# Score and output products of head pairs on array halves, with a reordered loop body

## The diff under test

Score products are issued for two units together: matmuls of partitions 0 to 63 and of 64 to 127 alternate and write two banks. Output products alternate in the same way between output partitions 0 to 63 and 64 to 127 of one bank. A pair now belongs to one tile and one half of the heads, with the tiles alternating. The projections are issued in another order, the queues of all engines in the body are reordered, the probabilities have four slots, the scaling of an expert pair's weights moves from GpSimdE to ScalarE, the counting for the routing takes another bank, part of the routing moves on to the next body, and the last group's rows are normalised and split tile by tile. VectorE's and ScalarE's bodies, reordered to match, are left out of the diff below.

```diff
-        arena = sb("arena", [P, 4 * DI + 6 * HU * R + 4 * HU * R + 2 * KI * N2], F16)
...
+        arena = sb("arena", [P, 4 * DI + 8 * HU * R + 4 * HU * R + 2 * KI * N2], F16)
...
+        ORDER = (0, 4, 1, 5, 2, 6, 8, 3, 7, 10, 9, 11)
+        POS = {n: k for k, n in enumerate(ORDER)}
+
+        def proj_bank(n):
+
+            return proj_ps[1 if n == 11 else POS[n] % 2]
+
+        def sh_bank(j):
+            return proj_ps[(11 + j) % 2]
...
-            def scores(g, u):
-                t, half, par = u // 4, u // 2 % 2, u % 2
-                if u == 0:
-                    pe.wait_ge(proj_lo, done(12, g, 7))
-                if not (isinstance(g, int) and g == 0 and u < 2):
-                    pe.wait_ge(exp_done, done(8, g, u - 2))
-                bk = score_ps[u % 2]
-                rows = slice(64 * par, 64 * par + 64)
-                pe.matmul(bk[0:R, 0:HU * R], maskl[rows, :], maskr[rows, :], start=True, stop=False)
+            def score_pair(g, w):
+
+                t, half = w % 2, w // 2
+                pe.wait_ge(proj_lo, done(12, g, POS[5] if half == 0 else POS[7]))
+                if not (isinstance(g, int) and g == 0 and w == 0):
+                    pe.wait_ge(exp_done, done(8, g, 2 * w - 1))
+                ts = slice(t * R, (t + 1) * R)
+                rows = [slice(64 * par, 64 * par + 64) for par in range(2)]
+                for par in range(2):
+                    pe.matmul(score_ps[par][0:R, 0:HU * R], maskl[rows[par], :], maskr[rows[par], :], start=True, stop=False)
                 for j in range(HU):
                     ch = 4 * half + j
-                    ts = slice(t * R, (t + 1) * R)
-                    ins = mm3(bk[0:R, j * R:(j + 1) * R],
-                              (qk[rows, 0, ch, ts], qk[rows, 1, ch, ts]),
-                              (qk[rows, 0, KI + ch, ts], qk[rows, 1, KI + ch, ts]), False, j == HU - 1)
-                ins.then_inc(scores_ready, 1)
-
-            def turn_probs(g, u):
+                    for n, (l, r) in enumerate(((0, 0), (0, 1), (1, 0))):
+                        for par in range(2):
+                            ins = pe.matmul(score_ps[par][0:R, j * R:(j + 1) * R], qk[rows[par], l, ch, ts],
+                                            qk[rows[par], r, KI + ch, ts], start=False, stop=j == HU - 1 and n == 2)
+                            if j == HU - 1 and n == 2:
+                                ins.then_inc(scores_ready, 1)
+
+            def turn_probs(g, u, later=False):
                 pe.wait_ge(probs_ready, done(8, g, u))
                 if not (isinstance(g, int) and g == 0 and u == 0):
                     pe.wait_ge(pt_lo, done(8, g, u - 1))
+                if later:
+                    pe.wait_ge(counted, g - 1)
                 for j in range(HU):
-                    ins = pe.transpose(pt_ps[0:R, j * R:(j + 1) * R], probs[0:R, u % 3, j, :], ident[0:R, 0:R])
+                    ins = pe.transpose(pt_ps[0:R, j * R:(j + 1) * R], probs[0:R, u % 4, j, :], ident[0:R, 0:R])
                 ins.then_inc(pt_ready, 1)
 
-            def attend(g, u):
-                t, half, par = u // 4, u // 2 % 2, u % 2
-                if u in (0, 4):
-                    pe.wait_ge(proj_lo, done(12, g, 9 + u // 2))
-                pe.wait_ge(pt_lo, done(8, g, u))
-                if par == 0 and not (isinstance(g, int) and g == 0 and u == 0):
-                    pe.wait_ge(ot_lo, done(4, g, u // 2 - 1))
+            def attend_pair(g, w):
+
+                t, half = w % 2, w // 2
+                pe.wait_ge(proj_lo, done(12, g, POS[8 + 2 * t + half]))
+                pe.wait_ge(pt_lo, done(8, g, 2 * w + 1))
+                if not (isinstance(g, int) and g == 0 and w == 0):
+                    pe.wait_ge(ot_lo, done(4, g, w - 1))
                 for j in range(HU):
-                    h = 2 * (4 * half + j) + par
-                    hs = slice(h * DH, (h + 1) * DH)
-                    ins = mm3(o_ps[64 * par:64 * par + 64, j * R:(j + 1) * R],
-                              (vv[0:R, 0, t, hs], vv[0:R, 1, t, hs]),
-                              (pt[0:R, u % 2, 0, j, :], pt[0:R, u % 2, 1, j, :]), True, True)
+                    for n, (l, r) in enumerate(((0, 0), (0, 1), (1, 0))):
+                        for par in range(2):
+                            h = 2 * (4 * half + j) + par
+                            hs = slice(h * DH, (h + 1) * DH)
+                            ins = pe.matmul(o_ps[64 * par:64 * par + 64, j * R:(j + 1) * R], vv[0:R, l, t, hs],
+                                            pt[0:R, par, r, j, :], start=n == 0, stop=n == 2)
                 ins.then_inc(pv_ready, 1)
...
             def count(g, last=False):
 
                 pe.wait_ge(route, NRT * g + CHOSEN)
                 if not last:
-                    pe.wait_ge(back_out, done(6, g, 4))
-                bk = score_ps[0] if last else back_ps
+                    pe.wait_ge(pt_lo, done(8, g + 1, 7))
+                bk = score_ps[0] if last else pt_ps
...
             def body(g, first, second, last):
+                later = not first and not second
+                project(g, 0)
                 if not first:
                     turn_probs(g - 1, 6)
-                    attend(g - 1, 5)
-                project(g, 0)
+                project(g, 4)
                 project(g, 1)
                 if not first:
                     turn_probs(g - 1, 7)
-                    attend(g - 1, 6)
-                if not first and not second:
+                project(g, 5)
+                if not first:
+                    attend_pair(g - 1, 3)
+
+                score_pair(g, 0)
+                if not first:
+                    out_proj(g - 1, 0)
+                if not last:
+                    turn_pixels(g + 1, 0, 0)
+                project(g, 2)
+                project(g, 6)
+                if later:
                     count(g - 2)
-                project(g, 2)
+                if not last:
+                    turn_pixels(g + 1, 0, 1)
+
+                score_pair(g, 1)
+                if not last:
+                    turn_pixels(g + 1, 1, 0)
+                turn_probs(g, 0, later)
+                project(g, 8)
+                if not last:
+                    turn_pixels(g + 1, 1, 1)
+                turn_probs(g, 1)
+                if not first:
+                    out_proj(g - 1, 1)
+                if not last:
+                    embed(g + 1, 0)
+                attend_pair(g, 0)
+                if not last:
+                    embed(g + 1, 1)
                 project(g, 3)
-                if not first:
-                    attend(g - 1, 7)
-                for s in range(4, 6):
-                    project(g, s)
-                if not first:
-                    out_proj(g - 1, 0)
-                if not last:
-                    turn_pixels(g + 1, 0, 0)
-                project(g, 6)
-                if not last:
-                    turn_pixels(g + 1, 0, 1)
-                if not first:
-                    out_proj(g - 1, 1)
-                if not last:
-                    turn_pixels(g + 1, 1, 0)
                 project(g, 7)
-                if not last:
-                    turn_pixels(g + 1, 1, 1)
-                project(g, 8)
-                if not last:
-                    embed(g + 1, 0)
-                scores(g, 0)
+
+                score_pair(g, 2)
+                turn_probs(g, 2)
+                project(g, 10)
+                turn_probs(g, 3)
+                if not first:
+                    turn_xf(g - 1)
                 project(g, 9)
-                scores(g, 1)
-                if not last:
-                    embed(g + 1, 1)
-                if not first:
-                    turn_xf(g - 1)
-                for s in range(2, UNITS):
-                    scores(g, s)
-                    turn_probs(g, s - 2)
-                    if s >= 3:
-                        attend(g, s - 3)
-                    if s == 2 and not first:
-                        gate(g - 1)
-                    if s in (2, 3) and not first:
-                        pe.wait_ge(proj_lo, done(12, g, 6 + s))
-                        shared_hidden(g - 1, s - 2)
-                    if s in (4, 5):
-                        project(g, 6 + s)
-                    if s == 6 and not last:
-                        turn_rows(g + 1)
-                    if s == 7 and not first:
-                        shared_down(g - 1)
+                attend_pair(g, 1)
+                if not first:
+                    gate(g - 1)
+                    pe.wait_ge(proj_lo, done(12, g, 9))
+                    shared_hidden(g - 1, 0)
+
+                score_pair(g, 3)
+                turn_probs(g, 4)
+                if not first:
+                    pe.wait_ge(proj_lo, done(12, g, 10))
+                    shared_hidden(g - 1, 1)
+                turn_probs(g, 5)
+                project(g, 11)
+                attend_pair(g, 2)
```

(278 more changed lines are left out.)

259 lines of the change are left out of this document (119 added, 140 removed).

## The computation

```python
h = tok(x)                                  # (64, 37, 256)
q, k, v = split(rms_norm(layernorm(h)) @ w_qkv)
attn = softmax((q * 64 ** -0.5) @ k.T)      # per image and head, 37 x 37
h = h + (attn @ v) @ w_out
xf = layernorm(h)
weights, idx = gate(xf)                     # two experts of 16 for each row
h = h + sum(weights * expert[idx](xf)) + shared(xf)
```

## The kernel as it stood

| what | value |
|---|---|
| time, median of 3 runs | 855.41 us (854.17 to 857.9) |
| profiled execution, time and span | 857.24 us and 855.4 us |
| busy in the span: TensorE, VectorE, ScalarE, GpSimdE | 681.6, 536.0, 428.4, 347.5 us |
| turn of the normalised rows (line 587), first and last of 11 x 4 | 49.3 and 588.1 us |
| ScalarE, one exponential of 111x111 and the read of its sum (line 842) | 357 and 210 ns |
| stretch from 660 to 700 us (last group, routing): TensorE, VectorE busy | 16.5 and 16.3 us |

### Its profile

One profiled execution on the slowest core, in us unless ns is written; L12 is line 12 of the kernel. 1 busy time (PEld: TensorE's weight loads), 2 busy tenths in 40 slices (PEclk: granted clock), 3 DMA queues, 4 the chain that ended last, 5 costly groups with the idle time before them and its releaser, 6 DMA issues.

```text
span 855.4 us, 20235 instructions
## 1 busy us (share of the span) xinstructions
PE 681.6 (80%) x6685; PEld 565.1 (66%) x6685; DVE 536.0 (63%) x1738; ACT 428.4 (50%) x1350; POOL 347.5 (41%) x451
## 2 busy tenths in 40 slices
PE   1447899999999999999999988999896369999000
PEld 1336688877877878787787777887775257776000
DVE  2555657857769596785776948769473534455333
ACT  2324647556566474665556637557462046665000
POOL 0120436284373754728437356253424200000675
PEclk9868899997999999999799999999988579999555
DMA  6331011110111101111011120010021335443454
GB/s 187 98 93 32 1 38 33 39 54 2 46 44 36 53 0 50 39 37 53 0 43 47 31 59 0 2 23 2 23 87 41 92 112 152 151 149 121 120 152 128
DMA packets 48812, 52.81 MB, mean 62 GB/s; under 512 B 10741, under 2 KB 43018, under 8 KB 48630
## 3 DMA queue, kind: packets, MB, share of 16 engines
q1 hardware_dynamic: 26342, 33.13, 12.3%
q0 software_dynamic: 9856, 10.86, 5.0%
q10 hardware_dynamic: 12560, 8.13, 3.2%
HBM read 35.28 MB, written 16.73 MB: 61 GB/s over the span
## 4 chain that ended last, share of the span: by engine, by line
PE 28%; POOL 26%; issue 25%; DVE 10%; DMA 6%; ACT 3%; ACTq 1%; SPq 1%; POOLq 1%; DVEq 0%
POOL arena L1685 5%; PE proj L489 5%; POOL xe_rows L1758 4%; POOL pair L1764 3%; PE proj L491 3%; PE proj L490 3%; DMA arena<-y_rows,slots 3%; POOL arena L1823 2%; PE front L489 2%; POOL w L1771 2%; PE back L489 2%; PE ptps L547 2%; PE score L759 2%; DMA bs2row<-in_L_ffn_bs_dram 1%; PE back L490 1%
## 5 line engine op out<-in xcount | busy, mean ns | idle before, releaser
L1685 POOL TENSOR_TENSOR arena<-arena,rinv 111x444 f32<-111x444 f32 x88 | 81.4, 925 | 149.3 <-DVE rinv L1075 149.3
L842 ACT ACTIVATE arena<-score,negmax 111x111 f32<-111x111 f32 x352 | 119.3, 357 | 42.8 <-DVE negmax L1070 42.4
L489 PE MATMUL proj<-xnt,wqkv 128*128 128x222 f16 x352 | 93.8, 266 | 3.5 <-DVE qk L1060 1.9
L1823 POOL DMA_INDIRECT arena<-y_rows,slots x44 | 41.9, 952 | 127.9 <-issue 123.6
L491 PE MATMUL proj<-xnt,wqkv 128*128 128x222 f16 x352 | 93.0, 264 | 0.0
L490 PE MATMUL proj<-xnt,wqkv 128*128 128x222 f16 x352 | 92.9, 264 | 0.0
L1060 DVE SCALAR_TENSOR_TENSOR qk<-proj,qk 128x444 f16<-128x444 f32 x88 | 53.9, 614 | 51.3 <-ACT qk L831 51.3
L831 ACT ACTIVATE qk<-proj 128x444 f16<-128x444 f32 x88 | 47.3, 538 | 67.5 <-PE proj L491 66.4
L842 ACT ACTIVATION_READ_ACCUMULATOR arena<-score,negmax 111x1 f32 x352 | 74.0, 210 | 0.0
L849 ACT ACTIVATE arena<-ptps 111x444 f16<-111x444 f32 x88 | 48.0, 546 | 48.1 <-PE ptps L547 47.5
L1758 POOL DMA_INDIRECT xe_rows<-xfh,slot_now x44 | 60.6, 1377 | 20.0 <-issue 20.0
(11 more groups left out here) (264 smaller groups left out, 2389.9 us busy)
## 6 DMA issues: line engine op xcount, KB each, us to landing
xin<-in_x_dram SPq DMA_DIRECT2D x22, 324.0 KB
xin<-xe_rows SPq DMA_DIRECT2D x54, 128.0 KB, 2.1
y_rows<-arena SPq DMA_DIRECT2D x54, 128.0 KB, 1.7
pair<-in_L_ffn_We_dram ACTq DMA_DIRECT2D x24, 256.0 KB, 3.4
hrows<-in_L_attn_w_qkv_dram SPq DMA_DIRECT2D x4, 768.0 KB, 7.4
out_dram<-hrows SPq DMA_DIRECT2D x30, 72.0 KB
wqkv<-in_L_ffn_be_dram SPq DMA_DIRECT2D x1, 2048.0 KB, 7.3
xe_rows<-zeros SPq DMA_DIRECT2D x9, 128.0 KB, 5.4
```

The source lines that it names most:

```text
L489: pe.matmul(dst, lh[0], rh[0], start=first, stop=False, **kw)
L842: ins = nc.scalar.activation(probs[0:R, u % 3, j, :], score_ps[u % 2][0:R, j * R:(j + 1) * R], ACT.Exp, bias=negmax[0:R, u, j:j + 1], accu ...
L1685: Q.tensor_tensor(probs[0:R, u % 3], probs[0:R, u % 3], rinv[0:R, u, :].unsqueeze(2).to_broadcast([R, HU, R]), ALU.mult).then_inc(probs_re ...
L1823: Q.indirect_dma_start(ypick[:, n % PICKS, :], None, y_dram, bass.IndirectOffsetOnAxis(slots[:, t, c:c + 1], 0)).then_inc(pick_in[n % PICK ...
```

## On the chip

The kernel now needs 6.7% more time.

The changed kernel takes 912.43 us (912.0 to 914.05) against 855.37 us for the kernel before: the ratio is 1.0666, with a 95% interval of 1.0639 to 1.0694. It is 57 us slower. The profiled execution took 912.27 us with a span of 910.5 us.

What follows compares the result with a forecast made beforehand. TensorE was taken to set the loop's pace. 4 us spared less 0.8 us net waits gave 3.2 us per body, 35 us in eleven, plus 3 us in the tail: 855 - 38 = 817 us, range 785 to 849.

Steps and rivals of the forecast that it cites:

- TensorE is spared at most 5.9 us per body; 4 were counted.: Score and output products, masks in the loop: two array halves at once save 5.9 us per body; 4 us counted.
- The doubt whether weight loads would prevent the overlap: Paired products: 16-column products are also spaced 50 ns, so weight loads or issue may set the spacing.
- What TensorE is spared shortens a body until something else binds.: Loop: TensorE, busy 95.7 and 95.0 of 100 us, sets the pace, so its spared time shortens each 53.9 us body.
- The new waits cost 0.8 us per body net of what the shorter GpSimdE queue gives.: Loop bodies: new waits, set against VectorE's shorter wait for GpSimdE's row scale, charged at 0.8 us per body net.
- The two named: Score pairs need both earlier exponentials, about 4.5 us of ScalarE; only the shared down-projection precedes the next body's first projection.
- GpSimdE's pair scaling moves to ScalarE, which has room.: Expert-pair scaling leaves GpSimdE's queue, easing VectorE's row-scale wait of 8.4 us in three bodies; ScalarE has room.
- The tail gains 3 us.: After the loop: the last group's tiles no longer wait for each other, an estimated 3 us saved.
- The strongest way to the other side, 872 us,: Halves do not overlap and paired exponentials idle TensorE 1.5 us more per body: about 872 us; slower overall had chance 0.14.

## Afterwards

### Why the prediction was wrong

It forecast 817 us, and the kernel takes 912.43 us. Main cause: the time taken off TensorE became waiting, and the new order added more. TensorE's idle time per body rose from 2.6 us (52.6 us with 50.05 busy) to 12.0 us (60 us with 47.97 busy). The largest piece that a single move isolated is GpSimdE's work on the low halves of the expert pair, the low fp16 halves of its weights. The new order puts it late in the body, where it runs beside VectorE's operations: moved earlier, ahead of the scale of the next group's rows, it alone gave back 20 us of the 57, 892.29 us.

- **TensorE is spared at most 5.9 us per body; 4 were counted.** Right, and nearer 5. 24 paired products take 0.72 us where the products of two units took about 1.25 (24 at 52 ns). With all products of one half issued ahead of those of the other, TensorE was busy for 51.2 us more over the kernel, 4.7 us per body. The doubt whether weight loads would prevent the overlap was unfounded: the spacing came to 30 ns. The Trainium skill, "TensorE: Matmul & The Clock Gate", "Part 3: Packing small matmuls", says that matmuls on different tiles of the array run concurrently; the trace agrees, with a factor of 1.7 for two halves.
- **"What TensorE is spared shortens a body until something else binds."** This is the step that failed. A busy share of 95% was read as the pace, and it was taken that several microseconds lay between this and the next limit. There was next to none. With the output products paired alone, in the loop order of the kernel before, the time fell by only 5 us of about 22 that TensorE was spared; with the score products alone it rose by 6 us; with both it rose by 16 us, to 872.79 us. For the output products the traces show the next limit: in the 17 us of a body in which five of its eight units of four heads run, TensorE was busy for 16.68 us and VectorE for 16.86 before the change. With the output products paired TensorE had 14.44 us to do in the same 17 us, VectorE still 16.66, and TensorE now waited for VectorE's work on the shared expert, 18.3 us from 130 to 560 us, where it had not waited before. VectorE's mean share of 76% had hidden this stretch.
- **The new waits cost 0.8 us per body net of what the shorter GpSimdE queue gives.** The mis-sized term. TensorE's waits rose by about 9.4 us per body. The two named, a score pair's wait for both exponentials of the pair before and the wait at the body's end, are there: 21.2 us from 130 to 600 us at the score pairs when the pairing stands in the loop order of the kernel before, and 2.5 us at the shared down-projection in each body of the changed kernel. Not named was the place of the low halves of the expert pair. There VectorE's addition, which reads and writes SBUF alone, took 3.5 to 3.8 us in place of 0.27 in seven bodies, and a normalisation stood behind the same work. The Trainium skill, "SBUF — State Buffer", section "Who interferes with whom", says that a VectorE operation in a two-port mode contends with GpSimdE for one port pair, and one with two SBUF inputs with a GpSimdE operation that reads SBUF; the one that comes second waits. The traces agree, though no row shows an operation's mode: three other kinds of VectorE operation on SBUF alone, one of 32 columns, took 1.7 to 4.6 us, singly or two in a row, when they came to run beside the low halves, and those that read one operand from PSUM kept their 0.45 to 0.69 us.
- **GpSimdE's pair scaling moves to ScalarE, which has room.** VectorE's wait for the scale of the experts' rows went as foreseen, in the same stretch from 8.4 us in three bodies to 0.4 in two. The bodies grew longer all the same; what this move alone gives was not run.
- **The clock.** It was not in the sum. After 3.27 us without work the projections started 0.42 us apart in place of 0.22, the 1.2 GHz level. 513 matmuls were busy for 47.97 us in a body with a mean granted clock of 0.89, and as many for 43.84 us in one with 0.97. Idle time thus gave back part of the spared work. How much of the 57 us it makes was not tried.
- **The tail gains 3 us.** It lost 6: from the last write of the normalised rows to the end the kernel takes 271.1 us in place of 264.9. The routing of the group before the last now stands among the last group's rows, from 682 to 714 us; that this is the cause was not run alone.
- **The strongest way to the other side, 872 us,** assumed that the halves do not overlap. They do, and the kernel was slower still. The paired exponentials were rightly suspected; beyond the two waits above the reordering was not priced.

What stays open: why the two pairings together cost more than the sum of the two alone, and half of what the reordering costs. By subtraction it costs about 41 us, of which 20 are the place of the low halves. For the other 20 the traces show waits: the third score pair waits 2.4 us for projections whose eviction stands on ScalarE behind the landing of the scatter; the shared down-projection waits 2.5 us, with the pairing alone 1.3; and from the last write of the normalised rows to the end it takes 271.1 us, with the pairing alone 267.2. The one run that moved the first of them moved the collision too, to VectorE's work on the token rows, and does not price it.

### What to carry to other kernels

An engine that is busy for 95% of a loop need not be its only limit, and the mean share of another engine hides the stretches in which it is full. Before work is taken off the first, read the shares of all engines in the stretch where that work stands, or take a little off and time that. When queues are reordered, write down beside each GpSimdE operation of over a microsecond which VectorE operations now run with it, and keep those that work on SBUF alone away; moving such a block alone changed this kernel by 20 us. Pairing units for one engine also pairs their waits on all others.

### What the runs showed of the hardware

Not expected was that a VectorE operation can be held across several GpSimdE operations in a row. The addition began at 329.74 us and ended at 333.24; in that time GpSimdE ended a normalisation and ran two operations of 2.13 and 1.15 us, and the addition of 0.27 us did not get done between them. A small operation is held too: a 32-wide product of 0.18 us took 2.28 us. Two array halves gave 30 ns per product of 111 columns, where one half in sequence gave 51.
